# The third group's down products in two pieces around the last output projection, and their sums behind the last LN

### What does this kernel compute?

```python
x = x + _L1_xattn_ref(_layernorm(x), ctx, Wq, bq, Wk, bk, Wv, bv, Wo, bo)   # 16 heads over the channel axis
x = x + _L1_ffn_ref(_layernorm(x), W_up, W_gate, W_down)

# _L1_ffn_ref, with the three weights rounded to -1, 0, 1 times a scale:
up, gate = einsum('bsd,ed->bse', x, wu), einsum('bsd,ed->bse', x, wg)       # 256 -> 1024
return einsum('bse,de->bsd', silu(up) * gate, wd)                           # 1024 -> 256
```

### What does the change do?

The piece `down4` now stands for half a group: `("down4", m)` is half m % 2 of group m // 2, that is 32 matmuls for two sequences into one bank. In the middle of the program and at the very end the two halves of a group stand one behind the other. In the tail the last pair's output projection stands between the two halves of group 2, and the sums of group 2 (`down4s`) have moved from ahead of the last LN (`rows4` of group 3) to behind it, ahead of `xt4` of group 3. The matmuls, sums and stores themselves are the same.

```diff
@@ around
-            side[3] += [("down4", g - 2), ("down4s", g - 2)]
+            side[3] += [("down4", 2 * g - 4), ("down4", 2 * g - 3), ("down4s", g - 2)]
@@ attention
-    p += [("prod", e + EB - 1), ("nd", 2 * g + 1), ("down4", g - 1), ("o1", 2 * g + 1), ("o1s", 2 * g + 1), ("down4s", g - 1),
-          ("rows4", g), ("xt4", g), ("ffn", e + EB)]
+    p += [("prod", e + EB - 1), ("nd", 2 * g + 1), ("down4", 2 * g - 2), ("o1", 2 * g + 1), ("down4", 2 * g - 1), ("o1s", 2 * g + 1),
+          ("rows4", g), ("down4s", g - 1), ("xt4", g), ("ffn", e + EB)]
     for n in range(e + EB + 1, e + 2 * EB):
         p += [("ffn", n), ("prod", n - 1)]
-    p += [("prod", e + 2 * EB - 1), ("down4", g), ("down4s", g)]
+    p += [("prod", e + 2 * EB - 1), ("down4", 2 * g), ("down4", 2 * g + 1), ("down4s", g)]
@@ tiles_of
-        return [("down4", m, "st", 1, 2) for m in two]
+        return [("down4", n, "st", 1, 2)]
@@ PE's part
-            def down4(g):
-                for n in range(2):
-                    room("down4", 2 * g + n)
-                    for j in (2 * n, 2 * n + 1):
+            def down4(m):
+                g, n = divmod(m, 2)
+                room("down4", m)
+                for j in (2 * n, 2 * n + 1):
...
```

### What did one profiled run look like?

How to read it: one execution, slowest core, us unless ns; L and a number is a source line. 1 busy time by engine, 2 the same in 40 slices (tenths; PEclk the granted TensorE clock), 3 DMA queues, 4 the chain that set the end, 5 groups by cost and what they waited for, 6 DMA issues and landing times. The chain is left out here.

```text
span 781.7 us, 11744 instructions
## 1 busy us (share of the span) xinstructions
PE 557.6 (71%) x4241; PEld 327.5 (42%) x4241; DVE 476.1 (61%) x1026; ACT 328.3 (42%) x488; POOL 249.2 (32%) x297
## 2 busy tenths in 40 slices
PE   3598979638787869223467767777675887776977
PEld 1376867527556757111122223234232343222534
DVE  2587475587834777466856777456876666650342
ACT  1023655425212666300235444344654457556422
POOL 2005553470772000235363035422442230000513
PEclk9799989778867999755586669589998999789979
DMA  9952073243228878236135103611035110111100
GB/s 263 280 159 68 24 258 133 58 109 86 81 101 173 167 174 210 95 55 95 33 73 106 32 22 65 116 41 44 7 73 99 16 44 3 31 14 24 28 28 27
DMA packets 97012, 68.73 MB, mean 88 GB/s; under 512 B 44265, under 2 KB 91003, under 8 KB 95995
## 3 DMA queue, kind: packets, MB, share of 16 engines
q1 hardware_dynamic: 91403, 56.18, 30.6%
q0 software_dynamic: 3504, 11.54, 5.1%
q10 hardware_dynamic: 2048, 0.27, 0.3%
HBM read 31.00 MB, written 24.38 MB: 71 GB/s over the span
## 5 line engine op out<-in xcount | busy, mean ns | idle before, releaser
L1785 DVE TENSOR_REDUCE M<-ps 128x2 f32<-128x512 f32 x256 | 163.5, 682 | 72.2 <-PE ps L1078 72.0
L1015 ACT ACTIVATE RW<-ps 128x1024 f32<-128x1024 f32 x128 | 128.5, 1025 | 133.4 <-PE ps L1078 119.5
L1078 PE MATMUL ps<-RS 128*128 128x128 f16 (+3 forms) x912 | 92.6, 261 | 27.5 <-issue 14.3
L1078 PEld LDWEIGHTS ps<-RS 128*128 128x128 f16 (+1 forms) x912 | 79.6, 128 | 40.8 <-issue 20.4
L1078 PE MATMUL ps<-RW,Vs 128*32 128x256 f32 x1024 | 83.8, 455 | 8.9 <-ACT wqkvo L1027 7.6
L1078 PE MATMUL ps<-RS,RW 48*128 48x256 bf16 (+1 forms) x448 | 59.4, 317 | 18.7 <-DVE M L1785 14.8
L1078 PE MATMUL ps<-tmp,xrow 48*128 48x256 bf16 x256 | 30.9, 325 | 40.0 <-DVE M L1785 30.1
L899 POOL TENSOR_TENSOR RS<-RS,RW 128x512 f16<-128x512 f32 x32 | 36.7, 1157 | 67.5 <-ACT RW L1063 67.5
L1078 PE MATMUL ps<-RW,RS 50*128 50x512 bf16 (+1 forms) x224 | 44.8, 399 | 9.2 <-DMA RW<-mlo 7.7
L1078 PEld LDWEIGHTS ps<-RS,RW 48*128 48x128 bf16 (+1 forms) x448 | 31.9, 106 | 45.9 <-DVE M L1785 21.9
L1078 PEld LDWEIGHTS ps<-RW,Vs 128*32 128x32 f32 x1024 | 30.0, 123 | 45.0 <-issue 20.5
(11 more groups left out here) (225 smaller groups left out, 979.3 us busy)
## 6 DMA issues: line engine op xcount, KB each, us to landing
sorted_scratch<-zero SPq DMA_DIRECT2D x1, 6144.0 KB, 21.1
expert_scratch<-RS SPq DMA_DIRECT2D x24, 256.0 KB, 2.5
RW<-in_wg SPq DMA_DIRECT2D x6, 384.0 KB, 6.3
RW<-in_wu SPq DMA_DIRECT2D x6, 384.0 KB, 6.2
RW<-in_w SPq DMA_DIRECT2D x3, 768.0 KB, 7.3
q_scratch<-RS SPq DMA_DIRECT2D x12, 192.0 KB, 2.9
acc<-in_x SPq DMA_DIRECT2D x4, 512.0 KB, 7.4
RS<-in_ctxT SPq DMA_DIRECT2D x8, 256.0 KB, 4.7
```

Source lines behind the costliest of these rows:

```text
L1015: act.activation(PT[:, k, :, :].rearrange("p i k -> p (i k)"), tile("st", n, 2), ACT.Exp, scale=float(HD) ** -0.5)\
L1078: return pe.matmul(out, lhsT, rhs, start=first, stop=last)
L1785: dve.tensor_reduce(M[:, 2 * p + kv // 2, at:at + 2], tile("smax", 2 * n + i).rearrange("p (a b) -> p a b", a=2), AX.X, ALU.max).then_inc( ...
```

### How fast was the old version?

| | us |
|---|---|
| median of 3 runs | 786.28 (781.49 to 789.05) |
| profiled execution, its own time | 783.44 |
| its span, from the first to the last instruction | 781.7 |
| mean granted TensorE clock in the span | 0.841 |
| PE busy / DVE / ACT / POOL | 557.6 / 476.1 / 328.3 / 249.2 |
| third group's feed-forward products, first to last down product | 720.6 to 743.8 |
| last group's feed-forward products, first to last down product | 752.5 to 777.3 |

### What did the forecast say?

No engine fills the span; the tail's serial chain through PE and DVE bounds this edit. 3.35 us from the order plus 0.4 from the clock, 3.75 off 785.07, gave 781.3 us, range 778.0 to 786.0.

### Did it help?

The edit saved 0.69% of the run time.

The changed kernel takes 778.12 us in the median of 18 runs (773.93 to 787.22); the kernel before, beside it, 785.51 (779.34 to 791.55, 18 runs). The ratio is 0.9931, with a 95% interval of 0.9905 to 0.9958: 5.4 us faster, between 3.3 and 7.5, and within the 1% that I gave 0.89. The ratio leaves disturbed executions out, the medians hold all of them. The profiled execution took 776.62 us, its span is 774.9.

What follows compares the result with a forecast made beforehand.

Steps and rivals of the forecast that it cites:

- the 1% that I gave 0.89: Whole time: chance 0.89 of a result within 1% (7.9 us), about what a measurement can tell from no change.
- The projection: Tail on PE: the last output projection starts 3.50 us earlier, with 0.55 us to spare after POOL's multiplications.
- The rival in which it waits: Tail on PE: the projection waits for late POOL multiplications, down to no gain, 785.1 us; chance 0.08.
- The LN: Last LN: still 4.92 us from projection to first transpose, 0.4 us idle after the second half; shortening taken as 0.
- The sums behind the LN: Tail on DVE: the four sums behind the normalisation delay the low halves, costing about 0.6 us, not 1.62.
- the gain on the stretch: Tail up to the last group's first products: they start at 749.1 against 752.45, 3.35 us earlier.
- The clock: Tail on PE: the clock still falls in a 2.2 us gap, costing 2.2 us against 2.6 now, 0.4 gained.
- the case that it stays up: Rival for the tail: the clock never falls, gain 5.95 us, 779.1 us; chance 0.18.
- the length of the lower clock in the products: Last group's feed-forward products: lower clock for 4.4 us after the gap, at a cost of half that, 2.2 us.
- the 15 to 16.5 us that I named: Sign in the changed profile: the last group's sixteen sets of up and gate products take 15 to 16.5 us.
- The sum: Whole time: 3.35 us from the order plus 0.4 from the clock, 3.75 us gained, 781.3 us; chance 0.67.
- the forecast's own spread: Whole time: a gain of 1.9 to 4.5 us, that is 780.6 to 783.2 us.

Runs made afterwards that it cites:

- e7: Changed kernel with the projection ahead of both halves of group 2's down products; ratio to the kernel before 0.9986 (0.9945 to 1.0027).
- e2: Kernel before with only the four sums moved behind the last LN, projection still behind both halves; ratio 1.0022 (0.9964 to 1.0079).
- e4: Changed kernel with the sums as two pairs, one ahead of the last normalisation, one behind the low halves; ratio to the kernel before 0.9960.
- e3: Kernel before with matmuls that nothing reads, 17 behind the last projection and 6 behind the last transposes; ratio 0.9988 (0.9948 to 1.0029).
- e5: Changed kernel with 8 matmuls that nothing reads behind the last transposes; ratio to the kernel before 0.9970 (0.9935 to 1.0005).
- e6: Changed kernel with the sums as two pairs and 7 matmuls that nothing reads behind the last transposes; ratio to the kernel before 0.9922.

### Why the prediction held, and where it didn't

*The projection.* It starts 1.86 us after the low-half product instead of 5.36: 3.50 us earlier, as said. POOL's multiplications ended at 739.08 (737.67 + 1.41), 0.55 us before it, as said. The rival in which it waits did not come about; e7 shows that the mechanism is real where the input is late.

*The LN.* 4.92 us from the projection to the transposes and 0.40 us of idle, both as said. That the LN doesn't get shorter without the sums is shown by e2.

*The sums behind the LN.* Forecast 0.6 us, measured 0.42 (10.51 against 10.09 in e4). One reading in this term was off: ACT's two high halves take 1.08 us in the earlier trace rows, not 1.2, which alone would have made the price larger. The first up product follows the projection by 8.65 us, where I had 8.77. With this the gain on the stretch is 3.47 us instead of 3.35; 0.40 of it is the lower clock that the transposes of before had (e3), and the order alone is 3.07.

*The clock.* That the gap is long enough for the lower level is right for four executions of five, and the case that it stays up, which I gave 0.18, is the fifth. The term that was mis-sized is the length of the lower clock in the products: I took 4.4 us, between two stretches of the trace, and it is 5.85 to 6.02 in the four (of 6.82 or 6.83 in all). It costs 2.9 us, not 2.2. The trace of the kernel before had longer ones, which the earlier trace rows leave out and which spoke against so short a value:

```profile
426.74:436.98 10.24, 9.12 (x65) 2.94 (x65) 5.54 (x10) 5.21 (x7) 0.00 (x0) 0.50 0.02 3
672.50:682.74 10.24, 9.36 (x65) 2.89 (x65) 5.84 (x11) 5.40 (x6) 1.41 (x2) 0.50 0.07 26
```

So the clock term was not 0.4 gained but 0.3 lost in those four, and 2.6 gained in the other. None of the five has its sixteen sets in the 15 to 16.5 us that I named: they took 16.7 to 16.8 or 13.81. The change did not shorten the low stretch in the products, it moved the fall from within the LN's gap to the gap behind the transposes. Why one execution escapes isn't shown by any run: the starts on PE from the low-half product to the first up product agree to 0.02 us between the five. The Trainium skill (TensorE: Matmul & The Clock Gate, "What's actually happening") says that the activity window behind the clock runs freely and doesn't start with the kernel; the five profiles agree with that, 13.81 us against 16.7 for the same work, but no run here shows the window itself.

*The sum.* By the rows of the tail, four executions of five gain 3.2 us and one 6.1, in the mean 3.8, against a forecast of 3.75. The two timed comparisons have 5.4 (3.3 to 7.5) and 4.2 us (1.6 to 6.9), which hold 3.8. The 3.8 lies so near the forecast by luck: it is a mean of two cases, 3.2 and 6.1, and no execution gave 3.75. That the median lies in the range is luck as well: it came out at 778.12, 0.12 above the low edge and 3.2 below the forecast; the medians of the two kernels lie 7.4 us apart there while the ratio says 5.4, more than the 1.9 to 4.5 of the forecast's own spread. What stays is the part ahead of the tail, which the change doesn't touch: in the five profiles of the changed kernel the low-half product stands at 737.77, 741.70, 738.84, 740.23 and 742.79, a spread of 5 us.

*What remains open.* Whether e4's shorter gap (1.67 us) keeps the clock up by itself: it did in its one profile. Whether the fillers hold the clock in every execution: e3, e5 and e6 have one profile each, and e5's time doesn't bear it out.

### What carries over to other kernels?

Where an engine takes its work in order, look for products that nobody waits for standing ahead of the one result that a serial chain (statistics, LN, transposes) waits for; cut them in two and put that result between, with the second part as the chain's cover. Side work that the chain's old cover hid needs a new cover: here DVE's free time under POOL's power held half of the sums for nothing, and its time behind the low halves, under PE's first up products, the other half (e4). Judge such an edit by a stretch between two instructions of the same execution, which repeats to 0.03 us here, and not by the time of a program whose unchanged part spreads by 5 us.

### What did the runs show of the hardware?

The same tail, with starts on PE that agree to 0.02 us up to the first up product, ran at the upper clock in one execution and at the lower for 6.82 or 6.83 us in four. In those four the clock fell 1.12 to 1.28 us into a gap of 2.09 us on PE behind 1.64 us of transposes; in the fifth the same gap passed at 1.00. After a longer idle it need not fall in the idle itself: in e7 it stayed at 1.00 through 3.56 us without work and fell 1.45 us after PE had begun again. Matmuls that nothing reads left at most 0.4 us of idle in the two gaps of e3, and in the second gap of e5 and e6, and the clock was 1.00 in the one profile of each. The kernel before, on which e3 is built, was at the lower clock for 10.24 us in both of its profiles; the changed kernel stayed up without fillers in one of five, and e4, which is e6 without fillers, in its only one, so e5 and e6 show less of it.
